# Softplus sum on GpSimd, Relu and absolute value from PSUM, and earlier id writes in a selective scan

## The edit

`delta`, the sum of max(z, 0) and the logarithm, moves from VectorE (one operation with the maximum in it) to GpSimd (an addition), in step 13, and `du` goes from step 13 to 14. ScalarE reads each half of z twice from PSUM, once with Relu and once with the absolute value; the absolute value over the whole tile in SBUF is dropped. The ids and weights of a k are written ahead of the state product of the step in which its scatters begin, not behind it; the running id is raised with them.

```diff
                 act.wait_ge(S["dt_ps"], 2 * b + h + 1)
-                nc.scalar.activation(zt[:, h * L:(h + 1) * L], pP[:], ACT.Identity,
+                nc.scalar.activation(zt[:, h * L:(h + 1) * L], pP[:], ACT.Relu,
+                                     bias=dtb[:, h:h + 1])
+                nc.scalar.activation(az[:, h * L:(h + 1) * L], pP[:], ACT.Abs,
                                      bias=dtb[:, h:h + 1]).then_inc(S["z_ready"], 1)
...
-            def pre_softplus(b, p):
+            def pre_softplus_exp(b, p):
                 act.wait_ge(S["z_ready"], 2 * b + 2)
-                nc.scalar.activation(az[:], zt[:], ACT.Abs).then_inc(S["pre_act"], 1)
...
+            def pre_delta(b, p):
+                pool.wait_ge(S["ln_ready"], b + 1)
+                if not early(b, 2):
+                    pool.wait_ge(S["da_ready"], (b - 1) * NS)
+                pool.sem_inc(S["passed"], 1)
+                nc.gpsimd.tensor_tensor(delta[:, p], zt[:], az[:], ALU.add
+                                        ).then_inc(S["delta_ready"], 1)
...
+            def write_meta(b, p, k):
+
+                words = rows[:].bitcast(U32)[:, p]
+                if k == 0:
...
+                    nc.gpsimd.tensor_copy(words[:, :, ID], idb[:]).then_inc(S["meta"], 1)
+                else:
+                    pool.wait_ge(S["sc_done"], b * 256 + 64 * k)
+                    pool.sem_inc(S["passed"], 1)
+                    nc.gpsimd.tensor_scalar(words[:, :, ID], words[:, :, ID], 1, None,
+                                            ALU.add).then_inc(S["meta"], 1)
+                nc.gpsimd.tensor_tensor(words[:, :, WEIGHT].bitcast(F32), ex[:, p, :, k],
+                                        rc[:, p], ALU.mult).then_inc(S["meta"], 1)
+                if k == TOPK - 1:
+                    pool.wait_ge(S["meta"], b * META + 2)
+                    pool.sem_inc(S["passed"], 1)
+                    nc.gpsimd.tensor_scalar(idb[:], idb[:], TOPK * L, None, ALU.add
+                                            ).then_inc(S["meta"], 1)
...
             def batch(b, p):
                 for n in range(NS):
+                    if n % JT == 0 and not early(b, 2):
+                        write_meta(b - 2, p, n // JT)
                     scaled_state(b, n)
...
                     if n == 13 and not late(b, 1):
+                        pre_delta(b + 1, 1 - p)
+                    if n == 14 and not late(b, 1):
                         pre_du(b + 1, 1 - p)
...
-            def pre_delta(b, p):
-                dve.wait_ge(S["ln_ready"], b + 1)
-                nc.vector.scalar_tensor_tensor(delta[:, p], zt[:], 0.0, az[:], ALU.max, ALU.add
-                                               ).then_inc(S["delta_ready"], 1)
...
-                if n == 13 and not late(b, 1):
-                    pre_delta(b + 1, 1 - p)
```

More of the change, by code:

```diff
@@ L546, in pre_part @@
                 nc.scalar.activation(bcs[:, p], pQ[0:96, :], ACT.Copy).then_inc(done, 1)
-            def pre_softplus(b, p):
+            def pre_softplus_exp(b, p):
                 act.wait_ge(S["z_ready"], 2 * b + 2)
-                nc.scalar.activation(az[:], zt[:], ACT.Abs).then_inc(S["pre_act"], 1)
-            def pre_softplus_exp(b, p):
-                act.wait_ge(S["pre_act"], 2 * b + 1)
                 nc.scalar.activation(az[:], az[:], ACT.Exp, scale=-1.0
@@ L557, in pre_softplus_ln @@
             def pre_softplus_ln(b, p):
-                act.wait_ge(S["pre_act"], 2 * b + 2)
+                act.wait_ge(S["pre_act"], b + 1)
                 nc.scalar.activation(az[:], az[:], ACT.Ln, bias=one_col[:]
@@ L668, in pre @@
                     pre_z(b, p, 1)
-                    pre_softplus(b, p)
                 elif slot == 11:
@@ L792, in post_shift @@
                                         ).then_inc(S["m3_ready"], 1)
+            def write_meta(b, p, k):
+                words = rows[:].bitcast(U32)[:, p]
+                if k == 0:
+                    pool.wait_ge(S["rows_ready"], b + 1)
+                    pool.wait_ge(S["slots_ready"], b + 1)
+                    pool.wait_ge(S["rc_ready"], b + 1)
+                    pool.sem_inc(S["passed"], 1)
[9 more added lines that the diff above has]
+                    pool.wait_ge(S["meta"], b * META + 2)
+                    pool.sem_inc(S["passed"], 1)
+                    nc.gpsimd.tensor_scalar(idb[:], idb[:], TOPK * L, None, ALU.add
+                                            ).then_inc(S["meta"], 1)
@@ L794, in scatter @@
             def scatter(b, p, k, j):
-                words = rows[:].bitcast(U32)[:, p]
                 if j == 0:
[L797 to L811, removed]
+                    pool.wait_ge(S["meta"], b * META + 2 * k + 2 + (k == TOPK - 1))
@@ L812, in scatter @@
                     pool.sem_inc(S["passed"], 1)
-                    if k == TOPK - 1:
-                        nc.gpsimd.tensor_scalar(idb[:], idb[:], TOPK * L, None, ALU.add
-                                                ).then_inc(S["meta"], 1)
                 c = j * TOPK + k
@@ L818, in scatter @@
                     rows_d, bass.IndirectOffsetOnAxis(ap=slu[:, p, c:c + 1], axis=0),
[L819 to L822, removed]
+                    rows[:].bitcast(U32)[:, p, j, :], None).then_inc(S["sc_done"], 16)
             def scatter_wide(b, p):
@@ L880, in _ @@
             pre_shift(1, 1)
+            pre_delta(0, 0)
             pre_du(0, 0)
@@ L1115, in _ @@
             pre_stats(1, 1)
-            pre_delta(0, 0)
             dve.wait_ge(S["stored"], CHUNKS)
```

## What the kernel has to compute

```python
delta = jax.nn.softplus(dr @ dt_proj_w + dt_proj_b)
deltaA = jnp.exp(jnp.einsum('bld,dn->bldn', delta, A))
deltaBu = jnp.einsum('bld,bln,bld->bldn', delta, B, u)
def step(h, inp):
    dA, dBu, Ct = inp
    h = dA * h + dBu
    y = jnp.einsum('bdn,bn->bd', h, Ct)
    return (h, y)
...
top_v, top_i = jax.lax.top_k(logits, TOP_K)
probs = jax.nn.softmax(top_v, axis=-1)
```

## Baseline

| | before |
|---|---|
| measured time | 1735.1 us |
| profiled execution, its own time | 1731.26 us |
| its span | 1729.5 us |
| busy in the span: TensorE, VectorE, ScalarE, GpSimd | 1444.7, 1459.0, 1061.4, 1246.0 us |
| busy from 100 to 1140 us (1040 us of the scan stage): TensorE, VectorE, ScalarE, GpSimd | 896.49, 988.06, 693.06, 858.82 us |

### Profiler output for the unedited kernel

The page is one execution under the profiler, slowest core; times in us unless marked ns, Lnnn a source line. Parts: engine busy times, 40 slices in busy tenths (PEclk is TensorE's granted clock), DMA queues, the critical chain, the costliest instruction groups (busy, mean ns, idle before and its releaser), DMA issues. The chain is left out here.

```text
span 1729.5 us, 27434 instructions
## 1 busy us (share of the span) xinstructions
PE 1444.7 (84%) x7081; PEld 834.9 (48%) x7081; DVE 1459.0 (84%) x2106; ACT 1061.4 (61%) x2135; POOL 1246.0 (72%) x1060
## 2 busy tenths in 40 slices
PE   3588888888888898898888988772499999999966
PEld 1233334333333343343333433331499999999822
DVE  3699999999999999999999999995377777777747
ACT  2765775766767757667677576544366666766601
POOL 3166688888888888898888888887476767667700
PEclk9699999999999999999999999996699999999989
DMA  6122222232322222322323223224244444444378
GB/s 74 56 74 72 80 97 91 83 117 79 109 90 101 96 93 84 116 78 109 95 99 104 83 85 109 72 81 133 83 117 119 115 114 122 117 117 118 102 269 289
DMA packets 139305, 183.52 MB, mean 106 GB/s; under 512 B 47683, under 2 KB 113999, under 8 KB 130966
## 3 DMA queue, kind: packets, MB, share of 16 engines
q1 hardware_dynamic: 108054, 133.75, 25.0%
q0 software_dynamic: 21504, 42.26, 7.1%
q10 hardware_dynamic: 9600, 5.79, 1.1%
HBM read 127.21 MB, written 56.60 MB: 106 GB/s over the span
## 5 line engine op out<-in xcount | busy, mean ns | idle before, releaser
L759 POOL TENSOR_TENSOR hc<-hs_wd,cs_bd 128x1024 f32<-128x1024 f32 x256 | 604.4, 2363 | 85.8 <-DVE hs_wd L937 53.7
L937 DVE TENSOR_TENSOR_SCAN hs_wd<-dA,pD 128x1024 f32<-128x1024 f32 x256 | 585.0, 2285 | 7.8
L1254 PE MATMUL pY<-hc,ident 128*128 128x512 f32 x1024 | 514.8, 622 | 1.8 <-POOL hc L759 0.9
L1498 POOL DMA_INDIRECT expert_out<-yo,xr x288 | 286.5, 995 | 129.5 <-issue 99.7
L926 DVE TENSOR_TENSOR pD<-du,pB 128x1024 f32<-128x1024 f32 x256 | 313.9, 1226 | 31.0 <-PE pB L1245 7.1
L1254 PEld LDWEIGHTS pY<-hc,ident 128*128 128x128 f32 x1024 | 199.9, 199 | 194.8 <-issue 184.2
L817 POOL DMA_INDIRECT expert_rows<-rows,slu x224 | 226.2, 1010 | 83.1 <-issue 37.0
L569 ACT ACTIVATE dA<-delta,a_neg 128x512 f32<-128x512 f32 x256 | 182.6, 713 | 140.0 <-DVE hs_wd L937 73.6
L1559 DVE TENSOR_SCALAR ut<-pU,bu 128x256 f32<-128x256 f32 x288 | 126.3, 480 | 110.8 <-PE pU L1627 110.2
L572 ACT ACTIVATE dA<-delta,a_neg 128x511 f32<-128x511 f32 x256 | 181.0, 707 | 0.0
L1643 PE MATMUL pO<-hs_wd,it 128*128 x1152 | 175.4, 288 | 0.0
(11 more groups left out here) (215 smaller groups left out, 2030.4 us busy)
## 6 DMA issues: line engine op xcount, KB each, us to landing
cs_bd<-c_rows SPq DMA_DIRECT2D x64, 1024.0 KB, 4.6
xr<-expert_rows SPq DMA_DIRECT2D x144, 194.0 KB
yk<-expert_out SPq DMA_DIRECT2D x16, 1024.0 KB, 8.1
expert_out<-yo,xr POOLq DMA_INDIRECT x288
xa<-in_L_attn_x_dram SPq DMA_DIRECT2D x16, 256.0 KB, 2.9
xb<-in_L_attn_x_dram SPq DMA_DIRECT2D x16, 256.0 KB, 3.3
x_mid<-x1s SPq DMA_DIRECT2D x16, 256.0 KB, 2.5
xm<-x_mid SPq DMA_DIRECT2D x16, 256.0 KB, 5.3
```

The costliest lines, as they stand in the source:

```text
L759: nc.gpsimd.tensor_tensor(hc[:, n % RING].rearrange("p (h l) -> p h l", h=HALF), hs[:, n % RING].rearrange("p (h l) -> p h l", h=HALF), cs ...
L937: nc.vector.tensor_tensor_scan(hs[:, n % RING], dA[:, n % RING], pD[:], 0.0, ALU.mult, ALU.add).then_inc(S["h_done"], 1)
L1254: last = mm(pY[:, h * L:(h + 1) * L], ident[:], hc[:, n % RING, h * L:(h + 1) * L], start=(n == 0), stop=(n == NS - 1))
L1498: nc.gpsimd.indirect_dma_start(yk_d, bass.IndirectOffsetOnAxis(ap=ids[:, u, sx, ID:ID + 1], axis=0), yo[:, u % 4, sx, :], None, bounds_che ...
```

## Forecast, written ahead of the run

VectorE was taken to bound the scan stage: 15 x 3.07 = 46 us of delta leave it, part returns as waiting for du, and 2 us per batch, 15 x 2 = 30 us, take 1735 to 1705 us, range 1688 to 1727.

## Measured

Run time stayed within half a per cent, down by 0.26%.

The changed kernel takes 1729.9 us (median of 18 executions, 1727.1 to 1735.7) against 1734.9 us (median of 18, 1731.5 to 1738.5): a ratio of 0.9974, 95% interval 0.9964 to 0.9985. It is 0.26% faster, some 5 us, where 30 us were forecast.

The account below looks back on a forecast made before the run.

Parts of the forecast that it names:

- 46 us on VectorE's path for the deltas: Scan stage, VectorE: fifteen of sixteen deltas lie in its path at 3.07 us each, so 46 us leave VectorE.
- delta and a state product on GpSimd seem to exclude each other: Batch end: delta starts just after a GpSimd state product, ends 1.1 us behind it, and costs VectorE 3.07 us on average.
- that VectorE bounds the stage: Scan stage: VectorE is busy for 95% of it, and delta stands on its path with no idle time before it.
- product 13 come 1 us sooner: GpSimd, batch end: state product 13, begun at 610.34 before, may come 1 us sooner; product, delta, scatter, product 14, du follow.
- the end of `du` near 620 us: GpSimd's chain of 4 x 2.36 + 1.2 us ends near 620 us; VectorE would want du near 617.5, not 620.75.
- 2 us per batch counted as won: Each batch: part of delta's 3.07 us returns as a wait for du, 2 us is won; 15 x 2 = 30 us.
- an engine with slack: ScalarE: its second pass over PSUM adds about 0.3 us per batch, in an engine with slack.
- the one for `du` that the prediction named: VectorE, next batch's start: part of the 3.07 us freed by delta is handed back as a wait for du.
- The other side: GpSimd is the true bound, 2.36 us enter each batch, earlier writes wait for scatters: batch grows 1 us, 1750 us; slower 0.08.
- GpSimd would run level with VectorE: Per batch: GpSimd's work hardly grows, but at about 63 us out of 67 it runs level with VectorE's about 64.

## Afterwards

### Why the prediction was wrong

The direction held (1729.9 against 1734.9 us, ratio 0.9974), the size did not: 1705 us were forecast, with a range from 1688 to 1727.

A batch here is one of the 16 sequences, worked on in 16 steps. Product 13 is GpSimd's multiplication of the state in step 13, `du` is GpSimd's product of delta and the input, and `drive` is VectorE's first operation of the next batch, which reads `du`.

**The main cause.** The 3.1 us per batch taken off VectorE came back as waiting in the same batch, because delta, now an addition of 2.36 us behind GpSimd's product 13, ends no sooner relative to that product than it did on VectorE, and two chains from delta to the next batch (ScalarE's exponentials for the router, GpSimd's `du`) are as long as VectorE's old path. From product 13 to the next `drive` it took 10.41 us before and 10.58 us after. With delta moved alone, ids and weights written late as before, the kernel took 1734.4 us (ratio 1.0002, 0.9989 to 1.0015), and VectorE waited 41.8 us where delta had cost it 37.5. With the change and delta put ahead of product 13, the same operations took 1698.4 us.

**Right: what delta cost VectorE, and why.** The prediction put 46 us on VectorE's path for the deltas and said that delta and a state product on GpSimd seem to exclude each other. VectorE is busy 40.9 us less after. With the product moved forward by the earlier ids alone, delta on VectorE fell from 3.12 to 2.25 us on average, with nothing changed in it. The Trainium skill, page "SBUF — State Buffer", section "Who interferes with whom", states that a VectorE operation with two SBUF inputs contends with a GpSimd operation that reads SBUF, that the contention is an exclusive lock, and that the order of issue decides which of the two is blocked; the trace agrees: delta ends about 1.1 us behind product 13, and at its shortest in the kernel before it takes 1.19 us.

**Wrong: that VectorE bounds the stage.** It was busy for 95% of it, but some of that was itself waiting, counted as busy: about two of the three microseconds of delta were spent on product 13. The chain that set the batch ran through GpSimd's product 13. The ids written early alone, which take no work off VectorE, took the kernel to 1727.2 us (0.9945), all that the change won. And in the one batch of the kernel before in which delta happened to start ahead of product 13, it took 1.22 us and the batch's end 7.38 instead of 10.41 us.

**Right in the chain, wrong in what was read from it.** The prediction let product 13 come 1 us sooner and placed the end of `du` near 620 us, while `drive` had started at 620.75. Product 13 did come 1.3 us sooner in its batch (56.94 instead of 58.24 us behind the batch's first `drive`), and the next `drive` followed the end of `du` at once. By the prediction's own numbers that chain gave 0.75 us per batch, or 11 us in 15 batches: some 1724 us. The step that failed is the next one, 2 us per batch counted as won, which did not follow from it. Measured: 68.65 to 67.5 us in a batch in whose middle TensorE's clock does not fall, 1.15 us. That 1724 lies near the measured time is in part luck: such a batch won more than 0.75 us, and falls of TensorE's clock, which were not in the sum, took most of it back.

**Missed: ScalarE's queue.** ScalarE was put down as an engine with slack, and only its second pass over PSUM was priced. It has slack, but it works in order: the first decay of the next batch waits 5.4 us for delta, and the exponentials that VectorE needs at the end of the batch stand behind it. This wait, 2.0 us per batch, is larger than the one for `du` that the prediction named (0.5 us), but `du` comes last by that half microsecond, so each of the two hides the other. Taking away one of the two gained little (1731.9 us with the exponentials alone sooner, 1726.6 us with `du` alone sooner); taking away both gave 1692.3 us.

**Missed: TensorE's clock.** In the profiled executions, batches in whose middle the granted clock falls to half take 1.4 to 3.4 us more. There were 5 of 13 before and 8 of 13 after, three of them long, which took back about 11 of the 15 us that the 13 batches would else have won. Against the forecast of 2 us per batch (26 us in 13 batches) that is about as much as the batch's end fell short by (26 - 15 = 11 us). The executions fit this: of the 18 of the changed kernel, the four with the lowest mean clock (0.950 and 0.951) took 1733.7 to 1735.7 us, the eleven with the highest (0.955 to 0.958) 1727.1 to 1733.5. But the falls are not what kept the kernel from 1705 us: with delta ahead of product 13 the clock still fell in the middle of 6 of 13 batches, and the time was 1698.4 us. That the change brings more falls is not shown: with delta moved alone it was 3 of 13, with the ids alone 7, with `du` alone sooner 13.

**The other side did not come.** The prediction feared that the 2.36 us would add to GpSimd's path and that the ids would wait for scatters. At 67.5 us per batch GpSimd was not full: with the same busy time, 1280.5 against 1280.9 us, another order made the kernel 31.5 us faster than the change. The forecast that GpSimd would run level with VectorE comes out where the order is right: in the fastest kernel, with the exponentials and `du` both sooner, VectorE's batch takes 64.94 us and GpSimd falls behind it by about 0.37 us per batch.

### What to carry to other kernels

Before work is moved off the busiest engine, ask what its longest operation waits for inside its own busy time: if an operation's length changes with another engine's timing, that engine may be the path. Follow the moved result to each of its readers, and to what stands behind those readers in their queues; when two chains end within half a microsecond of each other, as ScalarE's and GpSimd's did here, shortening one shows next to nothing, and both have to be cut. The place of an operation in an engine's order can be worth more than the engine: here two small shifts of order gave 38 us on top of a change that had given 5.

### What was not expected of the hardware

TensorE's granted clock dropped to 0.50 for 3 to 7 us in the middle of some batches (the 0.61 above is the mean of a stretch that holds the start of one); full and half are the levels of 2.4 and 1.2 GHz. The timeline of TensorE in the changed kernel shows a wait of 1.77 us for ScalarE shortly ahead of a fall here, where four products take 2.67 us:

```profile
593.42 1.09 PE L1237 MATMUL pQ<-bcf,rep 32*96 32x512 f32 x2 [1.77 <-ACT bcs L543]
...
596.67 2.67 PE L1257 MATMUL pY<-hc,ident 128*128 128x512 f32 x4
```

and the same wait with none here, where the same four products take 1.88 us:

```profile
942.73 1.09 PE L1237 MATMUL pQ<-bcf,rep 32*96 32x512 f32 x2 [1.77 <-ACT bcs L543]
...
945.09 1.88 PE L1257 MATMUL pY<-hc,ident 128*128 128x512 f32 x4
```

The Trainium skill, page "TensorE: Matmul & The Clock Gate", Part 1, states that the clock has these two states and that recent activity sets them; the trace agrees on the levels. Why the same wait is followed by a fall in one batch and not in the next stays open here; a run without that wait was not tried.
